# Gelu stage: where the output products stand, and how the second blocks of their slots are ordered

**Profile.** The page is one execution under the profiler, slowest core; times in us unless marked ns, Lnnn a source line. Parts: engine busy times, 40 slices in busy tenths (PEclk is TensorE's granted clock), DMA queues, the critical chain, the costliest instruction groups (busy, mean ns, idle before and its releaser), DMA issues. The chain is left out here.

```text
span 2466.2 us, 36023 instructions
## 1 busy us (share of the span) xinstructions
PE 2088.2 (85%) x12850; PEld 1155.0 (47%) x12851; DVE 1331.5 (54%) x2117; ACT 1290.4 (52%) x1634; POOL 818.1 (33%) x608
## 2 busy tenths in 40 slices
PE   6998699997975653788289887799999999999998
PEld 3444355554544442577155554344444444444443
DVE  5666435554555554122166675366666766666633
ACT  2444222222542221122134342698989989988997
POOL 4332211120005554000657511234434334334343
PEclk8999779998996665899578896899999999999999
DMA  2010211212523331576323311555565655556554
GB/s 54 27 34 8 85 59 59 69 55 85 198 89 107 104 100 43 161 209 198 95 64 114 105 59 60 143 162 158 163 162 153 163 155 159 159 160 163 155 151 117
DMA packets 280563, 281.24 MB, mean 114 GB/s; under 512 B 44998, under 2 KB 261654, under 8 KB 280278
## 3 DMA queue, kind: packets, MB, share of 16 engines
q1 hardware_dynamic: 246422, 233.49, 33.8%
q0 software_dynamic: 12288, 25.72, 3.5%
q10 hardware_dynamic: 21696, 19.93, 2.4%
HBM read 203.76 MB, written 75.25 MB: 113 GB/s over the span
## 5 line engine op out<-in xcount | busy, mean ns | idle before, releaser
L2326 ACT ACTIVATE BIG<-psA,b_s 128x1024 f32<-128x1024 f32 x784 | 809.8, 1116 | 89.8 <-PE psA L2265 82.2
L2254 POOL TENSOR_TENSOR BIG<-BIG 128x1024 f32<-128x1024 f32 x147 | 359.6, 2446 | 553.1 <-DVE BIG L2347 553.1
L2265 PE MATMUL psA<-x_r,w_r 128*128 128x512 f32 x1568 | 480.4, 427 | 20.4 <-DMA x_r<-hs_d 12.2
L2347 DVE SCALAR_TENSOR_TENSOR BIG<-psY,b_s,BIG 128x512 f32<-128x512 f32 x392 | 291.6, 749 | 247.6 <-PE psY L2275 246.8
L2265 PEld LDWEIGHTS psA<-x_r,w_r 128*128 128x128 f32 x1568 | 269.0, 190 | 330.5 <-ACT BIG L2326 244.9
L2275 PE MATMUL psY<-BIG,w_s 128*32 128x512 f32 x3136 | 400.9, 602 | 2.9 <-DVE BIG L2347 2.2
L1199 POOL DMA_INDIRECT xg_d<-xnb,SLOT x128 | 131.6, 1028 | 144.2 <-issue 75.4
L719 DVE TENSOR_REDUCE b_nm<-psN 112x32 f32<-112x512 f32 x128 | 83.1, 686 | 148.3 <-PE psN L616 147.8
L1774 POOL DMA_INDIRECT gath<-yg_d,SLOT x128 | 129.9, 1015 | 83.8 <-issue 42.9
L2275 PEld LDWEIGHTS psY<-BIG,w_s 128*32 128x32 f32 x3136 | 73.6, 108 | 160.9 <-issue 91.3
L719 DVE TENSOR_REDUCE a_nm<-psN 98x32 f32<-98x512 f32 x128 | 82.3, 685 | 90.8 <-PE psN L607 90.6
(11 more groups left out here) (394 smaller groups left out, 3242.9 us busy)
## 6 DMA issues: line engine op xcount, KB each, us to landing
BIG<-wt_d SPq DMA_DIRECT2D x784, 128.0 KB, 3.2
x_r<-hs_d SPq DMA_DIRECT2D x196, 128.0 KB, 3.5
xg_d<-ex SPq DMA_DIRECT2D x64, 264.0 KB, 3.6
xv<-xg_d SPq DMA_DIRECT2D x66, 256.0 KB, 3.1
BIG<-ypad_d SPq DMA_DIRECT2D x140, 120.0 KB
xv<-x SPq DMA_DIRECT2D x64, 196.0 KB, 2.6
hs_d<-xv SPq DMA_DIRECT2D x32, 392.0 KB
yg_d<-ex ACTq DMA_DIRECT2D x33, 256.0 KB, 3.6
```

What stands on the lines that cost most here:

```text
L2254: eng.tensor_tensor(gacc[:, w % 2], gacc[:, w % 2], gsum[:, a % 2], ALU.add).then_inc(Q["acc"], 1)
L2265: mm = eng.matmul(psA[m % 3][:, b * BLK:(b + 1) * BLK], w1_r[:, m % 16], x_r[:, w % 2, b * BLK:(b + 1) * BLK], start=True, stop=True)
L2326: eng.activation(hid[:, m % 8], psA[m % 3][:], ACT.Gelu, bias=b1_s[:, m % 16:m % 16 + 1]).then_inc(Q["gel"], 1)
L2347: eng.scalar_tensor_tensor(out=dst, in0=psY[use % 2][:], scalar=b2_s[:, g % 4:g % 4 + 1], in1=wb[:, g % 3, b * BLK:(b + 1) * BLK], op0=ALU ...
```

**Timings so far.**

- time, median of 3 runs: 2380.0 us (2377.41 to 2391.9)
- span of the profiled execution: 2466.2 us
- TensorE (PE) busy over the span: 2088.2 us, 85%
- ScalarE (ACT): 1290.4 us, 52%
- VectorE (DVE): 1331.5 us, 54%
- GpSimd (POOL): 818.1 us, 33%
- first products, L2265, 128x512: x1568, mean 427 ns
- second products, L2275, 128x512: x3136, mean 602 ns
- Gelu, L2326, 128x1024: x784, mean 1116 ns
- 1900 to 2100 us of the span: PE 197.96, DVE 132.43, ACT 180.97, POOL 80.59 us busy, granted clock 1.00

**Task.**

```python
h = x @ Wm + bm
t = h.reshape(bs * L_ * H, HD)                    # 8 heads of 32
...
hmid = gelu(einsum('td,edi->tei', t, W1) + b1)    # first product, 16 experts of 32 -> 128
eo = einsum('tei,eio->teo', hmid, W2) + b2        # second product, 128 -> 32
sel = take_along_axis(eo, topi[:, :, None], axis=1)
comb = (sel * topw[:, :, None]).sum(axis=1)
out = comb.reshape(bs, L_, d)
return out @ Wo + bo                              # output product
```

**Modification.** With c the part and m_ the half of the channels, the output products stood in slots 8c+11 and 8c+12 and now stand in 8c+11 and 8c+13 (the last part keeps its own slots). `apart(k)` is now also true for a slot whose only extra is an output product. The tables below it follow: slots of the routing transposes avoid slots of output products, and VectorE's routing steps avoid the slot ahead of one.

```diff
         FOLD = {4 * w + 6: w for w in range(NU)}
-        LAST = {8 * c + 11 + m_: (c, m_) for c in range(len(PARTS) - 1) for m_ in range(2)}
+        LAST = {8 * c + 11 + 2 * m_: (c, m_) for c in range(len(PARTS) - 1) for m_ in range(2)}
         LAST.update({4 * NU + 3 + m_: (len(PARTS) - 1, m_) for m_ in range(2)})
...
         def apart(k):
 
-            return not EXTRAS[k] or (EXTRAS[k] == ["fold"] and k + 1 not in LAST)
+            return EXTRAS[k] in ([], ["last"]) or (EXTRAS[k] == ["fold"] and k + 1 not in LAST)
```

**After the run.** Run time went up by 0.69%.

| | before | after |
|---|---|---|
| median | 2380.89 us (14 runs, 2373.54 to 2392.79) | 2399.51 us (14 runs, 2393.6 to 2408.26) |
| ratio to before | | 1.0069, 95% interval 1.0054 to 1.0084: some 13 to 20 us slower |
| span of the profiled execution | 2466.2 us | 2403.3 us |
| first fold product to the same fold product near the end (47 half parts) | 856.1 us | 875.5 us |

The profiled execution of the kernel before spent more in its earlier stages, so the spans are not compared. The last row is the distance between the starts of two fold products (L2286) in the Gelu stage, where the change acts. It grew by 19.4 us. A half part is the stretch from one fold product to the next, four slots; of these 47, 23 hold output products and 24 don't.

What follows compares the result with a forecast made beforehand. TensorE was taken to set the pace. Three slots per part stayed at 13.95 us, with some 0.05 us less per part where the routing slot moves: 0 to -2 us over 24 parts, forecast 2379 us, range 2369 to 2390.

Steps and rivals of the forecast that it cites:

- TensorE sets the pace, a plain slot takes 4.25 us: Gelu-stage slots without extras: TensorE runs without idle entries for 4.25 us, while ScalarE needs about 4.1 for four Gelus.
- The three slots behind the first output product take 13.95 us before and after: Per part: 4.78 + 4.46 + about 4.7 us before; 4.25 + 5.0 + 4.7 after, so 13.95 both times.
- The split saves ScalarE's wait but pays for more changes between kinds of product: Slots with an output product: the split order saves a 0.27 us ScalarE wait but adds changes between product kinds.
- Where the routing slot moves along to the freed slot, 0.05 us less per part: Plain slot between the output products: a routing slot moving there saves some 0.05 us per part; sum 0 to -2 us.
- VectorE's routing steps move by a slot and stay behind the buffers' releases: VectorE's in-order queue: routing steps shift by one slot and still stand behind the buffers' releases; no time was added.
- The rival that the prediction named: Split slots: a psY bank freed late makes TensorE wait 0.5 us in each of 48 slots, giving 2404 us.

**Why the prediction of no change was wrong.**

The forecast was 2379 us, no change, in a range of 2369 to 2390; the kernel took 2399.51 us, 1.0069 times the time before (1.0054 to 1.0084).

**The main cause.** In seven slots with routing transposes, TensorE now waits 1.87 us for a psY bank (one of the two that the second products and all extras share), 13.1 us in all, and behind two of these waits the granted clock halves for 3.4 us, about 1 us each (from one fold product to the next, four slots or half a part, these two took 21.00 and 21.20 us, the other five with such a wait 20.08). The bank is late because VectorE, which works in order, must finish a two-input routing step, L1632, ahead of the copy that frees it; the step takes 2.75 us in place of 0.69, since it is held up by GpSimd's 128x1024 add. The step came there because the tables of routing slots and steps are computed around the slots of the output products, which the change moved. That this is the cause was shown from four sides, each against the kernel before as timed beside it (2383.88 us for the first two, 2382.40 for the others). With the steps kept out of that slot the changed kernel took 2383.36 us, 0.9994 times before (0.9973 to 1.0015). With only the routing steps and their loads moved in the kernel before, it took 2397.19 us, 1.0056 times before (1.0035 to 1.0077), with six such waits. With GpSimd's add cut to 256 columns (768 left out) the step took 1.11 us, the waits 0.24, and the kernel 2384.06 us, 1.0003 times before (0.9975 to 1.0031). With two reductions in that slot in place of the two-input steps, beside the full add, no wait was left, and the kernel took 2383.24 us, 1.0008 times before (0.999 to 1.0027).

**A rule of the Trainium skill behind it.** The Trainium skill, page "SBUF — State Buffer", section "Who interferes with whom", says that a VectorE instruction with two inputs in SBUF (the on-chip memory) contends with a GpSimd instruction that reads SBUF, that the port pair the two share is an exclusive lock and the order of issue decides who is blocked, and that a `tensor_reduce` on trn2 never contends. The traces agree: the two-input step took 2.75 us beside the add and 0.69 free of it, and the reductions took 0.68 and 0.69 us beside the same add. They show the other direction too: the add, begun 0.17 us into L1629 (0.68 us long), took 2.75 us in place of 2.39.

**Point by point.**

- "TensorE sets the pace, a plain slot takes 4.25 us": right. The freed slot took 4.24 us after.
- "The three slots behind the first output product take 13.95 us before and after": too small by 0.14 us. The slot with the second output product took 5.14 us, not 5.0: two first matmuls, the output product and four more took 0.60 + 0.68 + 1.21, where the estimate had 0.55 + 0.68 + 1.15. Half a part with output products and no routing slot grew from 18.71 to 18.85 us in ten of sixteen cases; in the other six it took 19.23 us, for a reason that the estimate did not have (see the account).
- "The split saves ScalarE's wait but pays for more changes between kinds of product": right in kind. TensorE's waits for ScalarE fell from 8.2 us in 30 waits to 1.4 us in 5. With the second output product a slot later and the blocks kept together the half part took 19.24 us, and with both changes 18.85; with the split alone it took 18.82, against 18.71 before.
- "Where the routing slot moves along to the freed slot, 0.05 us less per part": right in sign. Seven half parts have it so and took 18.92 us, where one with output products and a routing slot took 19.17 before, 1.6 us less in all. The other seven routing slots stand in half parts without output products, as seven did before, and the waits are there.
- "VectorE's routing steps move by a slot and stay behind the buffers' releases": this is the step that failed. They moved by 3 or 4 slots, and in seven cases two of them came to stand ahead of the copy that releases the bank. It was said without reading which steps would then stand ahead of the routing slots, how long each takes there, and what runs beside it. The rival that the prediction named, a bank late behind a moved routing step, was the right mechanism, but priced at 0.5 us in each of 48 split slots, 24 us; the main cost was 1.87 us in seven slots that aren't split at all.

**The account.** From fold to fold the stage took 19.4 us more. The seven half parts with a late bank took 16.5 us more: 13.1 of waits, 2.0 at the low clock, and 1.4 beside them. In six half parts with output products, two routing steps stand ahead of the copy of the fold product, and TensorE waits 0.20 us for that copy; these took 19.23 us for 18.71, 3.1 us more in all, and with GpSimd's add cut to 256 columns they took 18.83. The ten others took 1.3 us more, and the seven with a routing slot in the freed slot 1.6 less. Together that is 19.3 us.

Something came back ahead of the first fold. Before, the stage took 31.4 us from its first product to its first fold, with a 2.24 us wait and 3.4 us at the low clock; in the changed kernel it took 27.5, and in the four experiments with its tables 27.4 to 27.6. There the first routing steps begin at slot 4 or 5, not at slot 0, where VectorE waited 21.5 us for their data; with the split alone, where the tables are those of before, it took 31.3. That the late data is the reason is read from the traces, and no run tried it by itself. The gain is about 4 us, and 19.4 - 4 = 15.4 us agrees with the measured 13 to 20.

So without the late banks the forecast of no change would have come out, but by luck in part: with the routing steps kept clear, the kernel takes 4.0 us more from fold to fold, most of it in the six half parts with a late fold copy, and about 4 us less ahead of the first fold.

**What to carry to other kernels.**

When a change moves a slot that other tables are computed around, list what moves with it, and read for each moved operation what stands behind it on its in-order engine. Price an operation by the row in the place where it will stand: here a VectorE step with two inputs took 2.75 us when it began while GpSimd's add ran and 0.69 without it, and a reduction took 0.68 or 0.69 either way. A buffer's release can stand at the end of such a queue. Keeping the side work out of the slot in front of it cost nothing in the total here; putting the releasing copy ahead of the side work might do as well, but was not tried.

**What the runs showed of the hardware.**

- The granted clock of TensorE fell behind waits of only 1.87 us, in 2 of 7 cases after the change, in 2 of 6 with the steps moved in the kernel before, and in 1 of 7 with the later place and the blocks kept together; behind the others it stayed at 2.4 GHz. Each drop lasted 3.4 us and cost 0.8 to 1.1 us. What sets the one case apart from the other was not tried.
- The add on GpSimd is held too: it took 2.75 us when it began 0.17 us into VectorE's two-input step of 0.68 us, and 2.39 beside the reductions.
- What the four routing transposes add depends on what stands around them. Their row shows 0.28 us between their start and that of the next product. A half part without output products took 0.56 us more with them (18.01 to 17.45 us, before), one with output products 0.46 more before (19.17 to 18.71) and 0.07 more after, in the freed slot (18.92 to 18.85).
